# Two cross-attention stages recast: one unrolled sequence of 64 half tiles, a value product turned on its side, and the maximum subtracted on VectorE

### What does this kernel compute?

```python
x = x + _L0_attn_ref(_layernorm(x), ...)
x = x + _L0_xattn_ref(_layernorm(x), ctx_1024, mask_BxSxS2_ff1, Wq, bq, Wk, bk, Wv, bv)
x = x + _L0_ffn_ref(_layernorm(x), ...)
x = x + _L1_attn_ref(_layernorm(x), ...)
x = x + _L1_xattn_ref(_layernorm(x), ctx_1024, ctx_1024, Wq, Wk, Wv, Wo)
x = x + _L1_ffn_ref(_layernorm(x), ...)

# _L0_xattn_ref, 16 heads of 32
q, k, v = (heads(a @ W.T + b) for a, W, b in ((x, Wq, bq), (ctx, Wk, bk), (ctx, Wv, bv)))
scores = jnp.einsum('bhqd,bhkd->bhqk', q / np.sqrt(32), k)
scores = scores + ((1.0 - attention_mask) * -10000.0)[:, None, :, :]
return jnp.einsum('bhqk,bhkd->bhqd', jax.nn.softmax(scores, axis=-1), v)

# _L1_xattn_ref: no bias, and
scores = jnp.where(jnp.tril(jnp.ones((Sq, Sk), dtype=bool)), scores, -jnp.inf)
return merged_heads(softmax(scores) @ v) @ Wo.T
```

### What does the change do?

Both stages are one unrolled sequence of 64 half tiles with no drain between chunks. The value product is turned: the values of a head (77 x 32) are the weights and the turned probabilities (77 x 128) the moving operand, with the output on 32 partitions for each head; a second set of matmuls with ones as weights gives the sums, spread over the same partitions. VectorE takes the reciprocal of 128 x 256 sums in place of 128 x 8. In xb the result goes straight into the output projection; in xa it is turned back on TensorE and added by VectorE. VectorE also does the subtraction of the maximum that GpSimd did. In xb the mask is added only for the steps of the first tile of each batch, and the maximum and the subtraction of the others read PSUM. The loads have another order, three buffers for x, and semaphores of their own.

```diff
-                        pool.wait_ge(*max_done(c, u + 1))
-                        s3 = s_sb[:, u % 4]
-                        pool.tensor_tensor(s3, s3, mx[:, u % 2].unsqueeze(2).to_broadcast([P, HB, SK]),
-                                           ALU.subtract).then_inc(sub_done.sem, 1)
...
+        masked = lambda g: not gated or (g // U) % CB == 0 and (g % U) // 2 == 0
+        turn_step = lambda c, t: (c - 1) * U + 1 + t
+        q_step = lambda c, m: (c - 1) * U + 5 + m // 2 * 2
...
+            def score(g):                       # VectorE
...
+                if masked(g):
...
+                    dve.tensor_tensor(s4, raw, row.unsqueeze(1).unsqueeze(1).to_broadcast([P, 2, 4, SK]), ALU.add).then_inc(add_done, 1)
+                    dve.wait_ge(add_done, adds(g))
...
+                dve.wait_ge(max_done, g + 1)
+                top = mx[:, g % 2].rearrange("p (m h) -> p m h", m=2).unsqueeze(3).to_broadcast([P, 2, 4, SK])
+                dve.tensor_tensor(s4, s4 if masked(g) else raw, top, ALU.subtract).then_inc(sub_done, 1)
...
+            def evict(v):
+                T, half = v // 2, v % 2
+                dve.wait_ge(pv_mm, v + 1)
+                if v >= 2:
+                    dve.wait_ge(o_done, v - 1)
+                dve.reciprocal(rec[:, half], ps[:, 4, 2 * P:]).then_inc(rec_done, 1)
+                dve.wait_ge(rec_done, v + 1)
+                if half == 0 and T >= 2:
+                    dve.wait_ge(o_mm, T - 1)
+                dve.tensor_tensor(oT[:, T % 2, 2 * half:2 * half + 2, :].rearrange("p k t -> p (k t)"), ps[:, 4, 0:2 * P], rec[:, half],
+                                  ALU.mult).then_inc(o_done, 1)
...
-                        for h in range(HB):
-                            i = pe.matmul(ps[:, 4, h * (HD + 1):(h + 1) * (HD + 1)], pT[:, v % 2, h, :],
-                                          pick(v1, b)[:, (v % 2) * HB + h, :], start=True, stop=True)
-                        i.then_inc(pv_mm.sem, 1)
...
+            def read(v):
...
+                for part_of in range(2):
+                    for k in range(2):
+                        at = (2 * part_of + k) * P
+                        for h in range(4):
+                            head = half * HB + 4 * k + h
+                            w = ones[:, :] if part_of else v_s[:, b, head * HD:(head + 1) * HD]
+                            i = pe.matmul(ps[h * HD:(h + 1) * HD, 4, at:at + P], w, pT[:, v % 2, 4 * k + h, :], start=True, stop=True)
+                i.then_inc(pv_mm, 1)
+
+            def put(T):
+                pe.wait_ge(o_done, 2 * T + 2)
+                if gated:
...
+                    for k in range(KD):
+                        i = pe.matmul(ps[:, 6 + n % 2, :], oT[:, T % 2, k, :], wo_s[:, k, :], start=k == 0, stop=k == KD - 1)
+                else:
...
+                    for k in range(KD):
+                        i = pe.transpose(ps[:, 5, k * P:(k + 1) * P], oT[:, T % 2, k, :], ident[:, :])
+                i.then_inc(o_mm, 1)
...
+            for g in range(G + LO + 1):
+                if g < G:
+                    score(g)
+                if 0 <= g - LT < G:
+                    turn_p(g - LT)
+                for c in range(1, NC):
+                    for t in range(TJ):
+                        if turn_step(c, t) == g:
+                            turn(c, t)
+                if 0 <= g - LV < G:
+                    read(g - LV)
+                for c in range(1, NC):
                     for m in range(KD):
...
+                        if q_step(c, m) == g:
+                            project_q(c, m)
+                if g >= LO and (g - LO) % 2 == 0 and (g - LO) // 2 < NT:
+                    put((g - LO) // 2)
```

More of the change, by code:

```diff
@@ L633, in stage_cross @@
     U = 2 * TJ
[L634 to L637, removed]
+    G = NC * U
+    NT = NC * TJ
+    LT, LV, LO = 2, 3, 6
     W4 = 4 * SK
+    XR = 3
     scale = 1.0 / float(np.sqrt(HD))
     biased = bq is not None
+    gated = wo is not None
     with Stage(nc, tag) as st:
@@ L656, in stage_cross @@
         mx = st.sb("mx", [P, 2, HB])
-        rec = st.sb("rec", [P, 2, HB])
+        rec = st.sb("rec", [P, 2, 2 * P])
         pT = st.sb("pT", [SK, 2, HB, P])
-        o = st.sb("o", [P, 2, TJ, D])
+        oT = st.sb("oT", [P, 2, KD, P])
         y = st.sb("y", [P, 2, TJ, D])
[L661 to L664, removed]
+        bn = st.sb("bn", [P, 2, TJ, 6])
@@ L665, in stage_cross @@
+        mv = st.sb("mv", [P, 2, TJ, 2])
+        rs = st.sb("rs", [P, 2, TJ])
+        half_c = st.sb("mhalf", [P, TJ])
+        ident_in = st.sem("ident_in")
+        kv_in = st.sem("kv_in")
+        q_in = st.sem("q_in")
         kv_mm = st.sem("kv_mm")
+        half_set = st.sem("half_set")
         zeroed = st.sem("zeroed")
         bias_set = st.sem("bias_set")
-        kv_set = st.sem("kv_set")
+        k_set = st.sem("k_set")
+        v_set = st.sem("v_set")
+        x_ld = [st.sem(f"x_ld{r}") for r in range(XR)]
@@ L681, in stage_cross @@
[L681 to L688, removed]
-        block = st.ctx.enter_context(nc.Block())
+        mask_set = st.sem("mask_set")
+        bn_done = st.sem("bn_done")
@@ new lines, in stage_cross @@
+        mv_done = st.sem("mv_done")
+        var_done = st.sem("var_done")
+        rs_done = st.sem("rs_done")
+        xn_done = st.sem("xn_done")
+        x_mm = st.sem("x_mm")
+        xT_done = st.sem("xT_done")
+        q_mm = st.sem("q_mm")
+        q_done = st.sem("q_done")
+        s_mm = st.sem("s_mm")
+        add_done = st.sem("add_done")
+        max_done = st.sem("max_done")
+        sub_done = st.sem("sub_done")
+        exp_done = st.sem("exp_done")
+        p_mm = st.sem("p_mm")
@@ new lines, in stage_cross @@
+        adds = lambda g: sum(1 for i in range(g + 1) if masked(i))
+        turn_step = lambda c, t: (c - 1) * U + 1 + t
+        q_step = lambda c, m: (c - 1) * U + 5 + m // 2 * 2
+        side, wide = [], []
+        for g in range(-U, G + LO + 1):
+            for c in range(NC):
+                for t in range(TJ):
+                    if turn_step(c, t) == g:
+                        side.append(("turn", c * TJ + t))
+                for m in range(KD):
+                    if q_step(c, m) == g:
+                        wide.append(("q", c * KD + m))
+            if g >= LO and (g - LO) % 2 == 0 and (g - LO) // 2 < NT:
+                (wide if gated else side).append(("out", (g - LO) // 2))
@@ L692, in _, with freed @@
+        def freed(events, n):
+            kind, i = events[n]
+            return {"turn": xT_done, "q": q_done, "out": y_done}[kind], i + 1
+        side_at = {e: n for n, e in enumerate(side)}
+        wide_at = {e: n for n, e in enumerate(wide)}
         @block.sync
         def _(sp):
-            stored.start(sp)
-            for dst, src in ((wk_s, wk), (wv_s, wv), (wq_s, wq), (ctxT, ctxT_d)) + (((wo_s, wo),) if wo is not None else ()):
-                sp.dma_start(dst[:, :, :], weight_view(src)).then_inc(consts_in, 16)
@@ L712, in main, with load_x, load_mask @@
[L712 to L718, removed]
+            def load_x(c):
+                sp.dma_start(x[:, c % XR], chunk_rows(x_in, c)).then_inc(x_ld[c % XR], 16)
+            def load_mask(c):
+                sp.dma_start(mask[:, c % 2], chunk_rows(mask_d, c)).then_inc(mask_in[c % 2], 16)
@@ new lines, in _ @@
+            sp.dma_start(wq_s[:, :, :], weight_view(wq)).then_inc(q_in, 16)
+            load_mask(0)
+            load_x(1)
+            if not gated:
+                load_mask(1)
+            else:
+                sp.dma_start(wo_s[:, :, :], weight_view(wo)).then_inc(q_in, 16)
+            load_x(2)
+            for c in range(NC):
+                if not gated and c + 2 < NC:
+                    sp.wait_ge(add_done, (c + 1) * U)
+                    st.plain(sp)
+                    load_mask(c + 2)
+                sp.wait_ge(y_done, part(c, TJ - 1))
+                st.plain(sp)
+                sp.dma_start(chunk_rows(x_out, c), y[:, c % 2]).then_inc(stored[c % 2], 16)
+                if c + 3 < NC:
+                    load_x(c + 3)
@@ L720, in _ @@
+            for p in range(2):
+                sp.wait_ge(stored[p], 16 * (NC // 2))
         @block.gpsimd
         def _(pool):
-            f.start_pool(pool)
-            sub_done.start(pool)
+            pool.memset(half_c[:, :], -0.5).then_inc(half_set, 1)
             pool.memset(kblk[:, :, :, :], 0.0).then_inc(zeroed, 1)
[L725 to L733, removed]
-                        pool.wait_ge(*max_done(c, u + 1))
-                        s3 = s_sb[:, u % 4]
-                        pool.tensor_tensor(s3, s3, mx[:, u % 2].unsqueeze(2).to_broadcast([P, HB, SK]),
-                                           ALU.subtract).then_inc(sub_done.sem, 1)
[L738 to L743, removed]
@@ L747, in _, with stats @@
+            rstd(0)
+            rstd(1)
+            for c in range(2, NC):
+                rstd(c)
         @block.vector
         def _(dve):
```

(170 more changed lines are left out.)

217 lines of the change are left out of this document (76 added, 141 removed).

### What does the profiler show before the change?

One profiled execution on the slowest core, in us unless ns is written; L12 is line 12 of the kernel. 1 busy time (PEld: TensorE's weight loads), 2 busy tenths in 40 slices (PEclk: granted clock), 3 DMA queues, 4 the chain that ended last, 5 costly groups with the idle time before them and its releaser, 6 DMA issues. The chain is left out here.

```text
span 6051.2 us, 75900 instructions
## 1 busy us (share of the span) xinstructions
PE 5511.8 (91%) x25424; PEld 2859.8 (47%) x25424; DVE 2560.9 (42%) x4175; ACT 1684.1 (28%) x2196; POOL 1241.9 (21%) x888
## 2 busy tenths in 40 slices
PE   9999979979999899799977888748999999999999
PEld 4444456644445444444434555533444444444444
DVE  3252334344443232455522333364555555455554
ACT  1010023322211100333312222113434444444443
POOL 1010023311112000000021111142333333333333
PEclk9999989989999899999988889759999999999999
DMA  1010011131012222889861000229878764854546
GB/s 52 16 41 7 17 61 45 37 93 37 16 28 70 89 104 83 211 196 216 179 232 68 30 30 30 82 77 339 282 257 278 247 229 148 281 180 155 175 155 229
DMA packets 440922, 771.64 MB, mean 128 GB/s; under 512 B 68082, under 2 KB 210934, under 8 KB 440260
## 3 DMA queue, kind: packets, MB, share of 16 engines
q1 hardware_dynamic: 379588, 725.35, 36.4%
q0 software_dynamic: 34304, 44.13, 3.8%
q10 hardware_dynamic: 26880, 0.19, 0.3%
HBM read 577.27 MB, written 116.79 MB: 115 GB/s over the span
## 5 line engine op out<-in xcount | busy, mean ns | idle before, releaser
L2527 PE MATMUL ex_ps<-ex_w,ex_xT 128*64 128x512 f32 x5376 | 1228.2, 599 | 15.9 <-DVE ex_w L2411 15.8
L2411 DVE COPY ex_w<-ex_shelf 128x4096 f32 x336 | 770.4, 2293 | 518.6 <-PE ex_ps L2527 378.3
L2462 ACT ACTIVATE ex_w<-ex_shelf 128x4096 f32 x168 | 607.8, 3618 | 1044.9 <-PE ex_ps L2543 1010.2
L2527 PEld LDWEIGHTS ex_ps<-ex_w,ex_xT 128*64 128x64 f32 x5376 | 373.6, 137 | 652.6 <-issue 610.1
L2543 PE MATMUL ex_ps<-ex_w,ex_hT 128*64 128x256 f32 x5376 | 610.5, 380 | 5.5 <-ACT ex_hT L2478 3.8
L2381 POOL DMA_INDIRECT out<-ex_y,ex_ix_out x168 | 288.2, 1716 | 1176.2 <-DVE ex_ix L2399 800.2
L2543 PEld LDWEIGHTS ex_ps<-ex_w,ex_hT 128*64 128x64 f32 x5376 | 389.4, 137 | 270.4 <-issue 99.9
L2364 POOL DMA_INDIRECT ex_x<-moe_xn,ex_ix x168 | 410.2, 2442 | 96.6 <-issue 50.4
L1288 PE MATMUL ff_ps<-ff_w,ff_hT 128*128 128x512 f32 x768 | 347.7, 596 | 0.8 <-DVE ff_w L1170 0.8
L1445 PE MATMUL pr_ps<-pr_w,pr_xT 128*128 128x512 f32 x768 | 337.5, 597 | 5.1 <-DMA pr_bias<-L_attn_bq 5.1
L1243 ACT ACTIVATE ff_gT<-ff_ps,ff_bet,ff_gam 128x128 f32<-128x128 f32 x384 | 144.3, 460 | 457.4 <-PE ff_ps L1296 457.3
(11 more groups left out here) (269 smaller groups left out, 7365.8 us busy)
## 6 DMA issues: line engine op xcount, KB each, us to landing
ex_shelf<-L_ffn_w SPq DMA_DIRECT2D x128, 2048.0 KB
ex_shelf<-L_ffn_wo SPq DMA_DIRECT2D x64, 2048.0 KB
cv_gt<-cv_g SPq DMA_DIRECT2D x320, 128.0 KB, 3.4
cv_vt<-cv_v SPq DMA_DIRECT2D x256, 128.0 KB, 4.2
ff_x<-x SPq DMA_DIRECT2D x16, 1024.0 KB
at_low<-x SPq DMA_DIRECT2D x8, 1024.0 KB
x<-at_acc SPq DMA_DIRECT2D x8, 1024.0 KB, 4.2
xa_x<-x SPq DMA_DIRECT2D x8, 1024.0 KB
```

The lines of the kernel that those rows point to most:

```text
L2411: dve.tensor_copy(w_s[n][:, :], pick(shelf[n], buf)).then_inc(w_set[n].sem, 1)
L2462: act.activation(w_s[2][:, :], pick(shelf[2], buf), ACT.Copy).then_inc(w_set[2].sem, 1)
L2527: mm = pe.matmul(ps[q * G:(q + 1) * G, which, 0:FQ], xT[:, p % 2, k, :], wu[which][:, k, q * FQ:(q + 1) * FQ], start=k == 0, stop=k == KD - 1)
```

### What were the times without the change?

| | |
|---|---|
| time, median of 3 runs | 6044.27 us |
| the profiled execution, its own time | 6053.26 us |
| its span | 6051.2 us |
| mean granted TensorE clock | 0.947 |
| TensorE matmuls busy | 5511.8 us (91%) |
| VectorE busy | 2560.9 us (42%) |
| ScalarE busy | 1684.1 us (28%) |
| GpSimd busy | 1241.9 us (21%) |
| first start to last start of the scores, xa | 816.8 to 1210.5 us |
| the same, xb | 3273.7 to 3844.8 us |

### Did it help?

Change in run time: -3.3%.

The changed kernel took 5841.69 us (median of 4 runs, 5833.82 to 5843.85) against 6042.18 us before: 0.9666 of the time, 95% interval 0.9649 to 0.9683.

The account below looks back on a forecast made before the run. The prediction took TensorE to bound both cross attentions before the change, with VectorE then setting the first's light steps. It summed +20 - 85 - 16 to about -80 us, giving 5965 us, range 5890 to 6050.

Parts of the forecast that it names:

- The direction, and the place: Whole kernel: faster by over 0.2% at chance 0.82, with minus 85 us in the second cross attention.
- The price of the reciprocal: VectorE, both cross attentions: 164 ns for one column, 208 for eight, so an estimated 1.5 us for 256.
- VectorE would pace the light steps of the first cross attention: First cross attention, steps without a query projection: VectorE wants about 5.8 us a step, TensorE about 4.5.
- The step that failed first: the product: Value product on TensorE, both stages: old 1.87 us a step, new 1.8, so it changes little.
- The base: Stage times before: about 50 us a chunk in the first cross attention, 582 to 597 us in the second.
- The prediction's own reserve: Both stages: if narrow groups do not overlap, 1.5 us more in 128 steps, +190 us, about 6120 us; slower 0.14.
- the forecast +20: First cross attention: 53 us a chunk where there were about 50, plus 20 us in all.
- The second: the second cross attention's time: Second cross attention: TensorE takes 7 to 8 us a step on average, stage about 500 us, minus 85 us.
- The third: the idling was put down to the drain: Target: 89 us of TensorE idling in the second cross attention, 39 us in the first, since no chunk drains any more.
- 8 each were forecast: Start of each cross attention: reordered loads and norms ahead of the key product save about 8 us.
- The strongest way to the other side in the prediction: Value product, both stages: narrow groups do not overlap, 3.4 us a step, time about 6120 us; slower 0.14.

### Why was the prediction wrong?

**What was right.** The direction, and the place: the steps of the second cross attention give most of it. The price of the reciprocal was estimated at 1.5 us from 164 and 208 ns for 1 and 8 sums, at "some 5 ns" for each further sum; it measures 1.75. Those two rows give 6.3 ns, and with that 1.77 us. That VectorE would pace the light steps of the first cross attention (those without a query projection) was right too, though it was busy 336 us in 64 steps, 5.25 us a step, and not the 5.8 it was given: with a copy (0.42 us) for the reciprocal that stage fell by 57 us, the second by 6. The Trainium skill, in "VectorE: DVE Perf Modes", section "First, the fixed hardware budget", says that the reciprocal is an iterative divide with a repeat count of 8, where an addition needs one slice. The trace agrees in kind: 1752 ns for 256 sums and 208 for 8 are 6.2 ns an element, where an addition of 512 columns and a multiplication of 256 (692 and 424 ns) differ by 1.05 ns an element.

**The step that failed first: the product.** The change turns the product of probabilities and values on its side: 32 narrow instructions with weights of 32 columns take the place of 16 with weights of 128. The prediction priced the new product at 1.8 us a step and said that it "changes little". It took that from instructions which fill half the array's columns, of which two overlap, and assumed that four groups would do no better. They do: sixteen instructions of 128 columns take 0.46 us, 29 ns each, against 109 ns for one over the whole array. The product takes 1.0 us, where the old one took 1.7 from start to start. With the old form put back alone, the second cross attention took 44.5 us more and the first 17.4. The prediction's own reserve, 6120 us if the narrow groups did not overlap, is no sum of its terms either: 190 us on 5965 make 6155.

The Trainium skill, in "TensorE: Matmul & The Clock Gate", section "Part 3: Packing small matmuls — row/col tiling", has matmuls in different column tiles run at the same time, with 2.38 times the speed measured for three; the trace agrees, with 109 / 29 = 3.8 times for four.

**The base was too short, too.** In the first cross attention the prediction expected 53 us a chunk against "about 50", +20 us in all. The 50 were read from a window of 400 us that ended before the last chunk had drained; to the next block's first matmul the stage took 424.7 us, 53 a chunk. After the change it took 406.9 us, 51 a chunk. So of the 38 us between the forecast +20 and the measured -18 some 20 are the short base, and the 17 us by which 8 chunks of 53 are too long are as much as the product measured. In the second the base of 582 to 597 us was 603.3 to the last row addition.

**The second: the second cross attention's time was mis-sized.** The forecast had about 500 us for its steps; they took 432. TensorE's work at full clock comes, by the starts in the trace after, to 1.05 us for the scores, 0.87 for turning the probabilities, 1.0 for the product, 3.5 for the output projection every second step, 7 for two query projections in two steps of eight, and 0.5 for turning the rows in four of eight: about 6.7 us a step, 427 in 64 steps, less some 15 for the first chunk's projections and turned rows, which come ahead of the first scores. The prediction took 7 to 8 us; the product alone, 1.8 us in place of 1.0, is 51 of the 68 us between 500 and 432 by this count, and 44.5 by the run. VectorE held up TensorE hardly at all: the mask put back in every step, 48 us of VectorE, cost 7.3.

**The third: the idling was put down to the drain, and the clock was left out of the sum.** Of the 90 us that TensorE idled in the second cross attention, the longest gaps, 8.86 to 10.05 us at the head of six chunks, came for the most part from the load of the next chunk's rows, which two buffers let start only when the chunk before was done. With the load alone issued early (and the loops unrolled for it) the kernel before got 32 us shorter in this stage, 23 in all. The drain put back alone in the changed kernel, with the early load kept, cost 57 us. Behind each gap the score matmuls took 2.42 us in place of 1.20, so each gap also slowed the work after it; the sum had no term for that. The output projection shows it over the stage: its matmuls average 669 ns before and 610 after.

**The main cause of the 200 us:** in the second cross attention TensorE, which bounds it, has less to do and hardly waits, and it runs at its full clock. It is busy 421 us in place of 514, idles 11 in place of 90, at a granted clock of 1.00 in place of 0.91. The number that shows it: with the drain, the old product and the turned output put back together, and the maximum, the mask and the loads left as changed, that stage took 626.2 us, 162 of the 172 us that the change had taken from it. Alone the drain is worth 57 us and the product 45; the rest, 60 us, is the turned output, by estimate some 17 us of transposes (32 times about 0.5 us), and what the three cost each other, with the clock back at 0.93. The early load adds 32 us by its own test. These sum to 194, more than 172. A reason is at hand: the kernel with the three parts put back drains through a reciprocal of 1.75 us in place of 0.21, and TensorE waits 25 us there for the division, where it waited 6.8 before. So the single shares hold to some 20 us. How the 60 us split between the turned output, its longer drain and the clock was not run by itself, and neither was GpSimd's subtraction in this stage.

**What gave little.** The subtraction of the maximum on VectorE is no gain that can be measured in the first cross attention: back on GpSimd that stage took 4.5 us less, and the same code differs by as much between profiles (424.7 and 429.1 us for this stage as it was before). The mask left out in the second gives 7.3 us. The first cross attention gives 18 us in its steps: it saves the product and the drain (with the drain alone put back it took 51 us more) and pays for them with the wide reciprocal (57). Ahead of the first scores, where the loads and norms were reordered, the first stage took 11 us less and the second 14, where 8 each were forecast; the reordering was not run by itself. The strongest way to the other side in the prediction, that narrow groups might not overlap, did not come.

### What carries over to other kernels?

Price a product by how much of the array's columns one instruction takes, and read the pace from the starts of a group: four groups of 32 columns ran almost four abreast. Read the base of a stage to the first instruction of the next, not to its last scores; here that alone was worth 20 us. When one engine idles in a pipelined loop, follow the longest gap to its first cause before giving it to the drain; here a load with too few buffers stood behind 38 of 90 us, and the clock made each gap dearer. Before an operation is widened to suit another engine, multiply it out: the reciprocal of 256 sums cost 112 us of VectorE in each stage, and in the stage that VectorE paces, a copy in its place made the stage 57 us shorter.

### What was not expected of the hardware?

A GpSimd instruction can hold up a VectorE one that starts with it. The normalisation of a row tile of the first cross attention on VectorE takes 541 ns in the kernel after and 1541 ns, the mean of 28, in the one where GpSimd subtracts the maximum there; there it starts at 1002.91 and the GpSimd subtraction at 1002.95 us for 1.22 us. That is 28 us more of VectorE for the same work. In the kernel before the two met the other way round: at 3441.06 VectorE's normalisation started first and took 0.54 us, and GpSimd's subtraction, 0.17 us behind it, took 1.45 us in place of 1.22:

```profile
3441.06 0.54 DVE L192 TENSOR_SCALAR xb_xn<-xb_x,xb_mv,xb_rs 128x512 f32<-128x512 f32 x1
3441.23 1.45 POOL L736 TENSOR_TENSOR xb_s<-xb_s,xb_mx 128x616 f32<-128x616 f32 x1 [0.39 <-DVE xb_mx L788]
```

The Trainium skill, in "SBUF — State Buffer", section "SBUF: two separate sides", says that the two engines share a port pair that one of them holds for a whole instruction while the other waits; the lengths above agree in kind, not in full: VectorE took 1.00 us longer beside 1.22 us of GpSimd, and GpSimd 0.23 us longer where 0.37 us of VectorE's instruction were left. VectorE's start is recorded as 0.04 us ahead of GpSimd's in the case where it was VectorE that waited.

Four narrow instructions of 128 columns ran in 116 ns against 109 for one wide one, so the narrow form lost almost nothing to issue at 29 ns an instruction.
